# A macaron transformer layer on eight cores: weight tiles of the two quantized products loaded from ScalarE's and GpSimd's queues instead of SyncE's

## The chip, the cores and the metric

The kernel runs on the 8 cores of one Trainium2 chip. Every core runs the same program on its own share: two of the sixteen sequences of 2048 tokens, 4096 tokens in all. There is no traffic between cores. The metric is the device time in microseconds of the slowest core.

The engines have short names in the profile: PE is TensorE (matrix products), PEld its weight loads, DVE is VectorE, ACT is ScalarE, POOL is GpSimd, SP is SyncE. Each has its own stream of instructions, worked through in the order written, and they meet through semaphores. Transfers (DMA) are instructions in the streams of SP and POOL here; the bytes are moved by 16 DMA engines per core.

## The reference

One layer of a "macaron" transformer on x of 16 × 2048 × 1024: half a feed-forward block, an attention block, half a feed-forward block, each behind a layernorm and added to x.

```python
x = x + 0.5 * ffn(layernorm(x), w1, conv_w, conv_b, w2)
x = x + attn(layernorm(x), slope_rate, qkvu_w, qkvu_b, out_w, out_b, theta)
x = x + 0.5 * ffn(layernorm(x), w1, conv_w, conv_b, w2)

def act_quant(x):                      # per token, 8 bits
    scale = 127.0 / clip(max(abs(x), -1), 1e-5)
    return clip(round(x * scale), -128, 127) / scale
def weight_quant(w):                   # the whole matrix, to -1, 0, 1
    scale = 1.0 / clip(mean(abs(w)), 1e-5)
    return clip(round(w * scale), -1, 1) / scale
def ffn(x, w1, conv_w, conv_b, w2):
    h = act_quant(x) @ weight_quant(w1).T        # 1024 -> 4096
    h = silu(depthwise_conv1d(h, conv_w) + conv_b)   # 3 taps along the tokens
    return act_quant(h) @ weight_quant(w2).T     # 4096 -> 1024
```

The attention is linear in the tokens (no softmax): q and k pass a silu and a rotation to 256 features a head, and the product of q and k is scaled by a lower-triangular mask. It isn't touched by the change.

## The kernel before

**Layout.** Features lie on partitions (128 at a time) and tokens in columns. x is 8 chunks of 128 features, the hidden layer 32 chunks.

**Stages.** A preparation rounds w1 and w2 to -1, 0, 1 times their mean and writes them in bf16 to the DRAM tensors `wq1s` (1024 × 4096) and `wq2s` (4096 × 1024). Then come the first feed-forward block (`ffn`, stage "ffna", which also computes the second layernorm in `ln2_window` and stores it to `y2s`), the attention, its output product (`attn_out`, which already quantizes the input of the last block and stores it to `rq3`), and `ffn` again (stage "ffnc", which loads that input to `rp`).

**Windows of `ffn`.** A stage has ten windows: for each of the two sequences one of 511 tokens (kind 0), three of 512 (kind 1) and one of a single token (kind 2), since the convolution shifts the tokens by one. The tiles xa and xb hold x of the even and odd windows. In a window:

1. The first product (line 753), for kinds 0 and 1, in eight groups `cg` of four chunks of 128 hidden features. A group needs 1 MB of `wq1s`, 128 partitions × 8 rows of 512 bf16, in the tile wba (even groups) or wbb (odd). A chunk is eight matmuls into one of five PSUM banks, so one chunk of a group finds a free bank while the group before is still being convolved, and three don't. `conv_group` follows: ScalarE evicts each chunk into the tile ar2 (lines 492 and 497), VectorE adds the two other taps (508 to 549), and ScalarE applies silu to the four chunks (line 556), after VectorE's last instruction of the group. The banks count as free after silu.
2. `hidden_rows`: the largest absolute value of each token over all 4096 features (line 660).
3. `round_hidden_grouped`: POOL multiplies g by the scale (line 569, 32 instructions), and VectorE rounds it into Rh (line 582), four chunks behind it.
4. `prep_rp` for the next window: in ffna a layernorm and quantization on all engines (`ln_quant`); in ffnc one load of rp from SP.
5. The second product (line 793): eight output chunks `fc`, each of 32 matmuls, with 1 MB of `wq2s` each, 128 partitions × 32 rows of 128 bf16, in wba and wbb in turn.
6. The result goes to ar2 (line 802), x is added, POOL stores it (`xs1` or `y`), `ln2_window` in ffna; then SP loads x of the window after the next.

**What sets the order.** Nothing is reordered: each engine's list is what the code appends. `K.rec` appends an instruction with its waits, `K.dma` (line 66) a transfer. In `emit` (line 84) the waits of an instruction come as instructions of their own ahead of it (line 92). All transfers of SP count on the semaphore `ld`, all of POOL on `gd`, and each waits until the one before it on the same semaphore has landed, so a queue has one transfer in flight. Both weight loads are on SP, written at the head of their group or chunk (lines 741 and 784); they wait for the matmuls that last read the tile:

```python
                    vw = k.dma("sy", wb[:].rearrange("p (c t) -> p c t",
                                                     c=NCH),
                               _drv(wq1s)[:, :, cg * 512:(cg + 1) * 512],
                               wait=[("te", wb_free[id(wb)])])
```

SP's list in a window is thus: eight w1 loads, in ffnc the load of rp, eight w2 loads, the load of x. POOL's list is: 32 multiplications, the store of the result, in ffna the store of the layernorm.

Of the kernel before, what the change touches and what calls it, by code (L numbers as in the profile page):

```python
# [34 lines left out]
class K:  # L35

    SELF = {"te": "te", "ve": "ve", "sc": "sc", "gp": "gp"}

    def __init__(self, nc):
        self.nc = nc  # L40
        self.recs = {e: [] for e in ENGS}
        self.cnt = {k: 0 for k in ("ld", "gd", "te", "ve", "sc", "gp")}
        self.pend = {e: [] for e in ENGS}

    def rec(self, eng, fn, wait=None, inc=None, drain=False):
# [18 lines left out]
        return self.cnt.get(self.SELF.get(eng, eng), 0)  # L64

    def dma(self, eng, dst, src, wait=None, slow=False):
        sem = "ld" if eng == "sy" else "gd"
        prev = self.cnt[sem]
        self.cnt[sem] += 16
        out = self.cnt[sem]  # L70
        w = self.pend[eng] + list(wait or ())
        self.pend[eng] = []
        if prev > 0:
            w.append((sem, prev))
        self.recs[eng].append(
            (lambda e, d=dst, s=src, sl=slow: e.dma_start(
                d, s, allow_slow_non_contiguous=sl),
             tuple(w), sem))
        return out
# [4 lines left out]
    def emit(self, sems, eng, e):  # L84
        for fn, waits, inc in self.recs[eng]:
            dedup = {}
            for s, val in waits:
                if val > dedup.get(s, -1):
                    dedup[s] = val
            for s, val in dedup.items():  # L90
                if val > 0:
                    e.wait_ge(sems[s], val)
            inst = fn(e)
            if inc is not None:
                inst.then_inc(sems[inc], 16 if inc in ("ld", "gd") else 1)


def _drv(ap):
# [3 lines left out]
def build(phases=("prep", "ffna", "attn", "attno", "ffnc"), debug_out=None,  # L102
          taps=False):
    nc = bass.Bass("TRN2", target_bir_lowering=False)
    k = K(nc)
# [135 lines left out]
    for dst, src in [(identf, idn), (trib, tri), (qb, qbT), (ob, obT),  # L241
# [15 lines left out]
          wait=[("ld", vld0)], drain=True)  # L257
# [422 lines left out]
    def ffn(x_src, x1_dst, do_ln2, rq_src, wait0):  # L680
# [53 lines left out]
        for wi, (sqi, kind, t0, w) in enumerate(wins):  # L734
# [3 lines left out]
            if kind != 2:  # L738
                for cg in range(8):
                    wb = wba if cg % 2 == 0 else wbb  # L740
                    vw = k.dma("sy", wb[:].rearrange("p (c t) -> p c t",
                                                     c=NCH),
                               _drv(wq1s)[:, :, cg * 512:(cg + 1) * 512],
                               wait=[("te", wb_free[id(wb)])])
# [2 lines left out]
                    for cl in range(4):  # L747
# [3 lines left out]
                        for ic in range(NCH):  # L751
                            vt = k.rec("te", lambda e, ic=ic, cl=cl, hb=hb,
                                       wb=wb: e.matmul(  # L753
                                hb[:, 0:TT],
                                wb[:, ic * 512 + cl * 128:
                                   ic * 512 + cl * 128 + 128],
                                rp[:, ic * 512:(ic + 1) * 512],
                                start=(ic == 0), stop=(ic == NCH - 1)),
                                wait=[("ld", vw), v_rpq[wi],
                                      ("ve", pf["ve"]), ("sc", pf["sc"])]  # L760
                                if ic == 0 else None, inc="te")
                        vts.append(vt)
# [18 lines left out]
                prep_rp(nx, vpool)  # L781
            for fc in range(NCH):
                wb = wba if fc % 2 == 0 else wbb
                vw = k.dma("sy", wb[:, 0:4096].rearrange(
                    "p (c t) -> p c t", c=HCH),
                    _drv(wq2s)[:, :, fc * 128:(fc + 1) * 128],
                    wait=[("te", wb_free[id(wb)])])
# [3 lines left out]
                for hc in range(HCH):  # L791
# [2 lines left out]
                        ob_[:, 0:w], wb[:, hc * 128:(hc + 1) * 128],  # L794
                        Rh[:, hc * 512:hc * 512 + w],
                        start=(hc == 0), stop=(hc == HCH - 1)),
                        wait=[("ld", vw), ("ve", vR), ("ve", pf["ve"]),
                              ("sc", pf["sc"])]
                        if hc == 0 else None, inc="te")
                wb_free[id(wb)] = k.v("te")  # L800
# [493 lines left out]
    if last_stage != "ffnc":  # L1294
# [5 lines left out]
        for i in range(8):  # L1300
# [4 lines left out]
                  xa[:].rearrange("p (c t) -> p c t", c=1),  # L1305
                  wait=[("ld", vx)])

    fin = [("gd", k.v("gd")), ("ld", k.v("ld")), ("ve", k.v("ve")),
           ("sc", k.v("sc")), ("te", k.v("te"))]
    k.rec("sy", lambda e: e.nop(), wait=fin)  # L1310

    build._k = k
    with contextlib.ExitStack() as st:
        sems = {}
        for s in ("ld", "gd", "te", "ve", "sc", "gp"):
            sems[s] = st.enter_context(nc.semaphore("sem_" + s))
        blk = st.enter_context(nc.Block())
        blk.sync(lambda e: k.emit(sems, "sy", e))
# [64 lines left out]
```

## Time and profile before

| | us |
|---|---|
| median of 3 runs | 9123.07 |
| lowest and highest run | 9114.69, 9132.58 |
| the profiled execution's own time | 9132.69 |
| its span on the slowest core (core 3) | 9131.2 |
| spans of the 8 cores | 9069.0 to 9131.2 |
| mean granted TensorE clock, of full speed | 0.695 to 0.697 |
| busy: PE, DVE, ACT, POOL | 3804.1, 3720.8, 1208.8, 792.0 |

The profile is one execution, taken on the slowest core. The busy times don't add up to the span, since engines run beside each other. DMA engines are busy 16.4% of the time for SP's queue and 4.3% for POOL's. Lines such as L793 are lines of the kernel before; L76 is the line in `K.dma` that issues every transfer, so transfers are told apart by their tiles (`wba<-wq1s` is a load of a w1 tile into wba). "SPq" marks an issue in SP's own stream. Numbers at the end of a tile's name are left out, so `ar` is ar2, and `xs` is xs1 or xs2.

### The profile page before, as it was taken

To read this page: it belongs to the slowest core of one execution; us is meant where nothing else is said; L and a number is where in the kernel's file an instruction comes from. 1 tells how busy PE (TensorE), PEld (TensorE's weight loads), DVE (VectorE), ACT (ScalarE), POOL (GpSimd) and SP (SyncE) were. 2 spreads that over 40 slices of the span, in tenths; PEclk is the share of its full clock that TensorE was granted. 3 is DMA by queue.
4 is the path that set the end of the run, shared out by engine and by line. 5 is a ranking of instruction groups with operands and counts; after the bars stand their busy time and mean duration, and the time that the engine had idled before them with its cause. 6 is when DMAs were issued, how large, how long until landed. Compare 5 with 4: busy or idle time off the path is not lost.

```text
span 9131.2 us, 52910 instructions; the slowest of 8 cores (9069.0 to 9131.2 us)
## 1 busy us (share of the span) xinstructions
PE 3804.1 (42%) x15718; PEld 1576.6 (17%) x15718; DVE 3720.8 (41%) x6328; ACT 1208.8 (13%) x1870; POOL 792.0 (9%) x739
## 2 busy tenths in 40 slices
PE   0035264443536343455555553333353353353353
PEld 0011021111112111222222221110121121121121
DVE  4444535443453543122222224443524533434534
ACT  0021110202011120111111111110110110210210
POOL 0001101020110102000000000000101102101102
PEclk9967676666767676667766676665676676676676
DMA  3312031232213123200000001111132133132133
GB/s 135 114 37 69 28 88 38 59 69 74 68 30 83 32 69 79 50 6 5 5 5 5 5 18 47 46 53 67 32 88 78 32 83 86 48 97 62 35 92 79
DMA packets 886070, 501.71 MB, mean 55 GB/s; under 512 B 695682, under 2 KB 835266, under 8 KB 882594
## 3 DMA queue, kind: packets, MB, share of 16 engines
q1 hardware_dynamic: 831666, 403.94, 16.4%
q0 software_dynamic: 54128, 94.38, 4.3%
q8 instruction: 138, 2.26, 0.1%
q14 instruction: 138, 1.13, 0.0%
HBM read 424.89 MB, written 83.89 MB: 56 GB/s over the span
## 4 chain that ended last, share of the span: by engine, by line
DVE 36%; PE 36%; DMA 9%; ACT 8%; issue 6%; POOL 2%; another core or an unknown queue 1%; DVEq 1%; ACTq 0%; POOLq 0%; SPq 0%
DVE Rh L582 6%; DVE bca L660 5%; PE psA L793 5%; PE psB L793 4%; PE psA L947 3%; PE psD L393 3%; PE psA L753 3%; DVE ar L513 3%; DVE g L536 3%; PE psB L947 3%; ACT g L556 3%; PE psB L753 2%; PE psG L753 2%; PE psE L753 2%; POOL g L569 2%
## 5 line engine op out<-in xcount | busy, mean ns | idle before, releaser
L569 POOL TENSOR_TENSOR g<-g,hbc 128x512 f32<-128x512 f32 (+2 forms) x640 | 710.4, 1140 | 3275.6 <-DVE hbc L341 3254.9
L582 DVE TENSOR_SCALAR Rh<-g 128x512 bf16<-128x512 f32 (+2 forms) x640 | 650.8, 1078 | 116.8 <-POOL g L569 104.3
L793 PE MATMUL psA<-Rh,wba 128*128 128x512 bf16 (+2 forms) x2560 | 513.3, 357 | 218.7 <-DMA wba<-wq2s 173.0
L793 PE MATMUL psB<-Rh,wbb 128*128 128x512 bf16 (+2 forms) x2560 | 471.3, 338 | 75.5 <-DMA wbb<-wq2s 74.0
L660 DVE TENSOR_REDUCE bca<-g 128x512 f32<-128x16384 f32 (+2 forms) x20 | 440.8, 22039 | 47.8 <-ACT g L556 40.4
L338 PE MATMUL psC<-rows,onesr 1*128 1x512 f32 (+2 forms) x80 | 69.7, 965 | 877.9 <-DVE Rh L582 786.0
L556 ACT ACTIVATE g<-g 128x512 f32<-128x512 f32 (+1 forms) x512 | 279.8, 616 | 848.9 <-DVE hedge L549 848.8
L947 PE MATMUL psA<-y,wqh 128*128 128x512 bf16 x1024 | 287.9, 432 | 221.0 <-ACT cosf L898 79.2
L350 PE MATMUL psF<-identf,bca 128*128 128x128 f32 (+1 forms) x132 | 36.3, 426 | 796.9 <-DVE bca L660 666.4
L793 PEld LDWEIGHTS psA<-Rh,wba 128*128 128x128 bf16 x2560 | 223.7, 103 | 520.8 <-issue 313.3
L947 PE MATMUL psB<-y,wqh 128*128 128x512 bf16 x1024 | 263.5, 403 | 95.1 <-ACT silk L959 31.8
L753 PE MATMUL psA<-rp,wba 128*128 128x512 bf16 x384 | 151.6, 565 | 347.6 <-DMA wba<-wq1s 183.2
L980 DVE COPY vtm<-psT 128x512 bf16<-128x512 bf16 x64 | 27.2, 425 | 644.6 <-PE psT L975 607.8
L793 PEld LDWEIGHTS psB<-Rh,wbb 128*128 128x128 bf16 x2560 | 215.5, 99 | 322.0 <-issue 84.3
L802 DVE TENSOR_TENSOR ar<-psA,hbc 128x512 f32<-128x512 f32 (+2 forms) x80 | 46.8, 585 | 540.0 <-PE psB L793 351.1
L753 PE MATMUL psA<-rp,wbb 128*128 128x512 bf16 x512 | 153.5, 454 | 186.5 <-ACT g L556 186.5
L497 ACT ACTIVATE ar<-psA,cb,cw 128x512 f32<-128x512 f32 x84 | 65.3, 777 | 1081.1 <-PE psA L753 425.6
L802 DVE TENSOR_TENSOR ar<-psB,hbc 128x512 f32<-128x512 f32 (+2 forms) x80 | 46.8, 585 | 391.3 <-PE psB L793 220.7
L323 PE MATMUL psC<-rows,onesr 1*128 1x512 f32 (+2 forms) x120 | 92.3, 859 | 257.2 <-DVE rows L1224 127.0
L393 PE MATMUL psD<-ar,onesc 128*1 128x512 f32 (+2 forms) x288 | 129.5, 605 | 144.9 <-DMA xs<-ar 126.3
L753 PE MATMUL psG<-rp,wbb 128*128 128x512 bf16 x384 | 123.8, 480 | 145.9 <-ACT g L556 145.9
L753 PE MATMUL psB<-rp,wbb 128*128 128x512 bf16 x384 | 123.5, 479 | 144.8 <-ACT g L556 144.8
(290 smaller groups left out, 6608.1 us busy)
## 6 DMA issues: line engine op xcount, KB each, us to landing
wba<-wq2s SPq DMA_DIRECT2D x80, 1024.0 KB
wbb<-wq2s SPq DMA_DIRECT2D x80, 1024.0 KB
wba<-wq1s SPq DMA_DIRECT2D x64, 1024.0 KB
wbb<-wq1s SPq DMA_DIRECT2D x64, 1024.0 KB
xs<-ar POOLq DMA_DIRECT2D x14, 2048.0 KB, 14.0
wfull<-w1T SPq DMA_DIRECT2D x1, 16384.0 KB
wfull<-w2T SPq DMA_DIRECT2D x1, 16384.0 KB
x4a<-xs SPq DMA_DIRECT2D x8, 2048.0 KB
```

The source lines that it names most:

```text
L323: vt = k.rec("te", lambda e: e.matmul(psC[0:128, 0:w], onesr[0:1, :], row_ap, start=True, stop=True), wait=wait, inc="te")
L393: vt = k.rec("te", lambda e, ch=ch: e.matmul(psD[0:1, 0:w], ones[:, 0:1], src[:, ch * 512:ch * 512 + w], start=(ch == 0), stop=(ch == NCH ...
L513: e.scalar_tensor_tensor(scr(cl, 1, 512), hb[:, 0:511], cw1, scr(cl, 1, 512), ALU.mult, ALU.add), wait=wt, drain=(cl == 0))
L536: e.scalar_tensor_tensor(gv(2, 512), hb[:, 0:510], cw0, scr(cl, 2, 512), ALU.mult, ALU.add), drain=(cl == 0))
L556: vsil = k.rec("sc", lambda e, c=c, ncol=ncol: e.activation(g[:, c * 512:c * 512 + ncol], g[:, c * 512:c * 512 + ncol], AF.Silu), wait=[(" ...
L569: vpool = k.rec("gp", lambda e, hc=hc, w=w: e.tensor_tensor(g[:, hc * 512:hc * 512 + w], g[:, hc * 512:hc * 512 + w], hbc[:, 0:w], ALU.mul ...
L582: vR = k.rec("ve", lambda e, hc=hc, w=w: e.tensor_scalar(Rh[:, hc * 512:hc * 512 + w], g[:, hc * 512:hc * 512 + w], MAGIC, -MAGIC, ALU.add ...
L660: vv = k.rec("ve", lambda e: e.reduce_max(bca[:, 512:512 + w], gvv, AX.X, apply_absolute_value=True), wait=[("sc", vs)], inc="ve", drain=True)
L753: wb=wb: e.matmul(hb[:, 0:TT], wb[:, ic * 512 + cl * 128: ic * 512 + cl * 128 + 128], rp[:, ic * 512:(ic + 1) * 512], start=(ic == 0), sto ...
L793: e.matmul(ob_[:, 0:w], wb[:, hc * 128:(hc + 1) * 128], Rh[:, hc * 512:hc * 512 + w], start=(hc == 0), stop=(hc == HCH - 1)),
L802: k.rec("ve", lambda e, ob_=ob_, w=w, a2=a2: e.tensor_tensor(a2(0, w), ob_[:, 0:w], hbc[:, 512:512 + w], ALU.mult), wait=[("te", vt), ("ve ...
L947: e.matmul(pb[:, 0:512], wqh[:].rearrange("p (a c t) -> p a c t", a=4, c=NCH)[:, pi, ic], y2[:, ic * T + b * S + tb * 512: ic * T + b * S ...
```

## The change

`K.dma` gets a table of semaphores for four queues, with `sd` for transfers issued by ScalarE and `vd` for VectorE (no transfer uses `vd`). The w1 loads are issued by ScalarE (`"sc"`), the w2 loads by GpSimd (`"gp"`). The places in the code, tiles, shapes and tile waits stay. A w1 load now waits for the last w1 load on `sd`, a w2 load for the last transfer of POOL on `gd`; matmuls wait on `sd` and `gd` in place of `ld`. The last instruction waits for the new semaphores too.

```diff
+    DMASEM = {"sy": "ld", "gp": "gd", "sc": "sd", "ve": "vd"}
...
     def dma(self, eng, dst, src, wait=None, slow=False):
-        sem = "ld" if eng == "sy" else "gd"
+        sem = self.DMASEM[eng]
         prev = self.cnt[sem]
         self.cnt[sem] += 16
...
                     wb = wba if cg % 2 == 0 else wbb
-                    vw = k.dma("sy", wb[:].rearrange("p (c t) -> p c t",
+                    vw = k.dma("sc", wb[:].rearrange("p (c t) -> p c t",
                                                      c=NCH),
                                _drv(wq1s)[:, :, cg * 512:(cg + 1) * 512],
                                wait=[("te", wb_free[id(wb)])])
...
-                                wait=[("ld", vw), v_rpq[wi],
+                                wait=[("sd", vw), v_rpq[wi],
                                       ("ve", pf["ve"]), ("sc", pf["sc"])]
                                 if ic == 0 else None, inc="te")
...
                 wb = wba if fc % 2 == 0 else wbb
-                vw = k.dma("sy", wb[:, 0:4096].rearrange(
+                vw = k.dma("gp", wb[:, 0:4096].rearrange(
                     "p (c t) -> p c t", c=HCH),
                     _drv(wq2s)[:, :, fc * 128:(fc + 1) * 128],
                     wait=[("te", wb_free[id(wb)])])
...
-                        wait=[("ld", vw), ("ve", vR), ("ve", pf["ve"]),
+                        wait=[("gd", vw), ("ve", vR), ("ve", pf["ve"]),
                               ("sc", pf["sc"])]
                         if hc == 0 else None, inc="te")
```

ScalarE's list at the first groups of the first window, before (L492 evicts a chunk, L556 is silu, L460 and L463 end the quantization of the input):

```order
L460 ACTIVATE rows<-rows 1x512
L463 ACTIVATE rows<-rows 1x512
L492 ACTIVATE ar_85<-psA,cb,cw 128x511
L492 ACTIVATE ar_85<-psB,cb,cw 128x511
L492 ACTIVATE ar_85<-psE,cb,cw 128x511
L492 ACTIVATE ar_85<-psF,cb,cw 128x511
L556 ACTIVATE g<-g 128x511 x4
L492 ACTIVATE ar_85<-psG,cb,cw 128x511
```

and of the change (three lines further down in the code, so L495 is L492, L559 is L556, L79 issues transfers):

```order
L463 ACTIVATE rows<-rows 1x512
L466 ACTIVATE rows<-rows 1x512
L79 DMA wba<-wq1s 128x8x512
L495 ACTIVATE ar_85<-psA,cb,cw 128x511
L495 ACTIVATE ar_85<-psB,cb,cw 128x511
L495 ACTIVATE ar_85<-psE,cb,cw 128x511
L495 ACTIVATE ar_85<-psF,cb,cw 128x511
L559 ACTIVATE g<-g 128x511 x4
L79 DMA wbb<-wq1s 128x8x512
L495 ACTIVATE ar_85<-psG,cb,cw 128x511
```

The load of the second group stands behind the silu of the first, and so in every group after it.

POOL's list over the end of the first window and the start of the second, before:

```order
L569 TENSOR_TENSOR g<-g,hbc 128x511 x32
L76 DMA xs<-ar_85 128x8x511
L76 DMA y2s<-y2st 128x8x511
L569 TENSOR_TENSOR g<-g,hbc 128x512 x32
L76 DMA xs<-ar_85 128x8x512
```

and of the change:

```order
L572 TENSOR_TENSOR g<-g,hbc 128x511 x32
L79 DMA wba<-wq2s 128x32x128
L79 DMA wbb<-wq2s 128x32x128
L79 DMA wba<-wq2s 128x32x128
L79 DMA wbb<-wq2s 128x32x128
L79 DMA wba<-wq2s 128x32x128
L79 DMA wbb<-wq2s 128x32x128
L79 DMA wba<-wq2s 128x32x128
L79 DMA wbb<-wq2s 128x32x128
L79 DMA xs<-ar_85 128x8x511
```

All eight w2 loads stand behind the window's multiplications and ahead of the store of its result. SP's list at the same place, before (end of the second product of the first window, start of the second window):

```order
L76 DMA wba<-wq2s 128x32x128
L76 DMA wbb<-wq2s 128x32x128
L76 DMA xa<-xT 128x8x512
L76 DMA wba<-wq1s 128x8x512
L76 DMA wbb<-wq1s 128x8x512
```

and of the change, where the loads of x follow one another:

```order
L79 DMA wfull<-w1T 128x8x4096
L79 DMA wfull<-w2T 128x32x1024
L79 DMA xa<-xT 128x8x512
L79 DMA xb<-xT 128x8x512
L79 DMA xa<-xT 128x8x512
```

The w1 load no longer has the load of x ahead of it; what it has ahead is ScalarE's work of the window before.

## Rows read from the trace of the kernel before

**Rows 1.** The page: the chain that ended last, by engine, share of the span.
```profile
DVE 36%; PE 36%; DMA 9%; ACT 8%; issue 6%; POOL 2%; another core or an unknown queue 1%; DVEq 1%; ACTq 0%; POOLq 0%; SPq 0%
```

**Rows 2.** Waits, engine PE: who waited for whom, us in total, times, longest.
```profile
PE psA L753 <- ACT g L556: 331.0, 32, 21.3
...
PE psA L753 <- DMA wba<-wq1s: 183.2, 8, 54.2
```

**Rows 3.** Timeline, one w1 group in ffna: start us, us, instruction, [idle before <-releaser].
```profile
2904.52 3.57 PE L753 MATMUL psG<-rp,wba 128*128 128x512 bf16 x8 [9.36 <-ACT g L556]
...
2910.82 1.89 PE L753 MATMUL psB<-rp,wba 128*128 128x512 bf16 x8
...
2912.81 0.78 ACT L497 ACTIVATE ar<-psB,cb,cw 128x512 f32<-128x512 f32 x1 [0.95 <-PE psB L753]
...
2913.76 0.75 DVE L513 SCALAR_TENSOR_TENSOR ar<-psF,cw,ar 128x511 f32<-128x511 f32 x1 [11.71 <-ACT ar L497]
...
2921.46 2.19 ACT L556 ACTIVATE g<-g 128x512 f32<-128x512 f32 x4 [7.88 <-DVE hedge L549]
```

**Rows 4.** Timeline, SP's queue: a window of ffna, and the start of ffnc.
```profile
2874.20 0.36 SPq L76 DMA_DIRECT2D wba<-wq1s  x1
...
3006.09 0.36 SPq L76 DMA_DIRECT2D wbb<-wq2s  x1
...
6372.02 0.36 SPq L76 DMA_DIRECT2D wba<-wq1s  x1
6377.06 0.36 SPq L76 DMA_DIRECT2D wbb<-wq1s  x1
```

**Rows 5.** The page, costliest groups: silu; busy us, mean ns of one, idle before.
```profile
L556 ACT ACTIVATE g<-g 128x512 f32<-128x512 f32 (+1 forms) x512 | 279.8, 616 | 848.9 <-DVE hedge L549 848.8
```

**Rows 6.** Timeline, the start of a window of ffna.
```profile
2857.34 0.36 SPq L76 DMA_DIRECT2D wba<-wq1s  x1
...
2864.73 3.57 PE L753 MATMUL psA<-rp,wba 128*128 128x512 bf16 x8 [2.87 <-DMA wba<-wq1s]
```

**Rows 7.** Timeline, ffnc: from the first window's last multiplications to the second window's convolution.
```profile
6589.65 11.06 POOL L569 TENSOR_TENSOR g<-g,hbc 128x511 f32<-128x511 f32 x8
...
6634.98 7.07 PE L793 MATMUL psA<-Rh,wba 128*128 128x511 bf16 x32
...
6641.89 7.07 PE L793 MATMUL psB<-Rh,wbb 128*128 128x511 bf16 x32
...
6673.77 7.07 PE L793 MATMUL psB<-Rh,wbb 128*128 128x511 bf16 x32
...
6683.14 0.93 POOL L76 DMA_DIRECT2D y<-ar  x1 [82.44 <-DVE ar L809]
...
6702.52 3.56 PE L753 MATMUL psA<-rp,wba 128*128 128x512 bf16 x8 [21.68 <-DMA wba<-wq1s]
...
6712.30 0.75 DVE L513 SCALAR_TENSOR_TENSOR ar<-psA,cw,ar 128x511 f32<-128x511 f32 x1 [15.35 <-ACT ar L497]
```

**Rows 8.** Timeline, the last window of one column.
```profile
9080.89 5.92 POOL L569 TENSOR_TENSOR g<-g,hbc 128x1 f32<-128x1 f32 x32 [6.58 <-DVE hbc L341]
...
9118.73 0.99 PE L793 MATMUL psA<-Rh,wba 128*128 128x1 bf16 x32 [4.70 <-DMA wba<-wq2s]
...
9124.48 0.99 PE L793 MATMUL psB<-Rh,wbb 128*128 128x1 bf16 x32 [4.75 <-DMA wbb<-wq2s]
```

**Rows 9.** Groups by form, engine POOL, transfers: busy us, mean ns of an issue.
```profile
L76 POOL DMA_DIRECT2D wqh<-qwT x32 | 28.4, 888 | 1524.1 <-PE psB L947 1181.5 <-issue 206.7 <-DMA wqh<-qwT 132.2
...
L76 POOL DMA_DIRECT2D wq2s<-p1wq x8 | 6.0, 755 | 187.9 <-DVE p1wq L306 187.9
L76 POOL DMA_DIRECT2D wq1s<-p1wq x8 | 4.4, 555 | 199.4 <-DVE p1wq L306 199.4
```

**Rows 10.** The tile wqh: its loads from POOL, issue to landing.
```profile
DMA to landing us min/median/max: 4.4/4.6/32.4
```

**Rows 11.** The page, DMA issues: KB each, median us to landing.
```profile
y<-ar POOLq DMA_DIRECT2D x6, 2048.0 KB, 14.8
```

More of the change, by code:

```diff
@@ L41, in __init__ @@
         self.recs = {e: [] for e in ENGS}
-        self.cnt = {k: 0 for k in ("ld", "gd", "te", "ve", "sc", "gp")}
+        self.cnt = {k: 0 for k in ("ld", "gd", "sd", "vd", "te", "ve",
+                                   "sc", "gp")}
         self.pend = {e: [] for e in ENGS}
@@ L94, in emit @@
             if inc is not None:
-                inst.then_inc(sems[inc], 16 if inc in ("ld", "gd") else 1)
+                inst.then_inc(sems[inc], 16 if inc in ("ld", "gd", "sd", "vd") else 1)
 def _drv(ap):
@@ L1306, in build @@
                   wait=[("ld", vx)])
-    fin = [("gd", k.v("gd")), ("ld", k.v("ld")), ("ve", k.v("ve")),
-           ("sc", k.v("sc")), ("te", k.v("te"))]
+    fin = [("gd", k.v("gd")), ("ld", k.v("ld")), ("sd", k.v("sd")),
+           ("vd", k.v("vd")), ("ve", k.v("ve")), ("sc", k.v("sc")),
+           ("te", k.v("te"))]
     k.rec("sy", lambda e: e.nop(), wait=fin)
@@ L1314, in build @@
         sems = {}
-        for s in ("ld", "gd", "te", "ve", "sc", "gp"):
+        for s in ("ld", "gd", "sd", "vd", "te", "ve", "sc", "gp"):
             sems[s] = st.enter_context(nc.semaphore("sem_" + s))
```

## The prediction, made before the changed kernel ran

> **What bounds the kernel now.** I read the page's chain first: no engine holds it, vector and matrix work take 36% each, transfers 9% [rows 1]. So a change of transfer queues is worth what the few waits on transfers are worth, against any wait that it makes. The waits of the matrix engine come next: in the first product (line 753) one bank alone waits 331 us for ScalarE's silu, and 183 us in eight places for w1 tiles, the starts of windows [rows 2]. Then the timeline of one w1 group. Three chunks of eight matmuls run from 2904.52 to 2912.55 (the fourth ran before silu, in the spare bank); ScalarE evicts the last at 2912.81, VectorE convolves from 2913.76, silu starts at 2921.46 and takes 2.19 [rows 3]. That repeats every 18.84 us: (3006.09 − 2874.20)/7 [rows 4]. The w1 load costs nothing in it, since SP issues it when the group two back has left the tile, some 12 us before it is read.
>
> **Part 1: w1 loads behind silu.** A load now stands in ScalarE's stream behind the silu of the previous group. Its own conditions (tile free, load before landed) hold by then; what holds it is the place. The first silu waits for the last vector instruction of the convolution, so the load can't be issued before silu starts. The four silus take 2.19 together where each alone takes 0.616 [rows 5], so later ones are handed over while the first runs; I let the load go 0.3 us after silu's start (bounds: 0.1, and 2.2 if the queue has to empty). A load of 1 MB from wq1s took 5.04 us undisturbed (6372.02 to 6377.06, when the next load, which waits for it, was issued) [rows 4] and 7.39 from issue (2857.34) to first matmul beside stores [rows 6]. I take 5.2 plus 0.3 to the matmul, since nothing else of this core moves there. So matmuls start 5.8 after silu's start; before, they started 2.35 after it. That is +3.45. The chunk that ran in the spare bank during the convolution now waits too, so four chunks stand on the path where three did: +1.75 (the last ones are 1.73 apart, row 1.89 long) [rows 3]. Together +5.2 per group. Groups 2 to 8 of 16 windows: 112 × 5.2 = **+582**. Bounds: load 5.0 and issue at once, +4.8 (538); load 7.4, +7.1 (795); issue only after silu, +7.1 (795). The clock: the first chunk after a pause takes 3.57 and the last 1.89 [rows 3], the lower and the higher of the two levels. The pause grows from 9 to about 14 us; if all four stayed low they would take 13.6 instead of some 8.7, up to +4.9 per group (+550). I take nothing: after a pause of 21.68 the convolution began 9.8 us after the first matmul (6702.52 to 6712.30), which leaves 8.6 for four chunks [rows 7], so only the first was slow.
>
> **Part 2: w2 loads from POOL.** Each is 4096 rows of 256 bytes. No row shows POOL load such a shape, so its time L is bounded. From SP, in the last window, where nothing but loads is waited for, one follows the other in 5.75 (9118.73 to 9124.48) [rows 8]. POOL's issue takes longer than SP's 0.36, and grows with rows: 0.555 for 128 rows, 0.755 for 512, 0.888 for 1024 [rows 9], 0.25 to 0.58 ns per further row; 4096 rows give an estimate of 1.7 to 2.7. If packets start only after it, L is 5.75 − 0.36 + 1.7 to 2.7, 7.1 to 8.1. Low end 5.75. High end: POOL's 1024-row loads of 256 bytes land after 4.6 [rows 10], four of them 18.4. I take **L = 7.6**, near the issue rows, since the short qwT loads carry a cast and four fixed parts. Now each kind of window, against 6.91 for one chunk of 32 matmuls (6634.98 to 6641.89) [rows 7]:
> Stage ffna, six windows that prepare the next one: a whole layernorm and quantization stands between POOL's multiplies and the matmuls, so two loads are hidden, six are load-bound: 6 × 0.69 = 4.1, together +25.
> Four windows before a one-column window: matmuls start about 4 us after the multiplies (an estimate: the last rounding and the broadcast) and both tiles were there. Before: 4 + 1.7 for a slow first chunk + 8 × 6.91 = 61; now 8 L + 7.2 = 68. +7 each, +28.
> Stage ffnc, six windows: multiplies end at 6600.71, the last matmul chunk at 6680.84, 80.1 later, since the rp load and then the first w2 load stood in SP's queue [rows 7]. Now w2 starts at the multiplies' end beside rp (I add 4 for sharing): 8 L + 7.2 + 4 = 72. −8 each, −48.
> One-column windows: in the last of each stage matmuls end at 9125.47, 38.7 after the multiplies at 9086.81 [rows 8]; now 8 L + 1.3 = 62.1, +23 each; in the two middle ones the next window's work or the rp load hides most, +4 each. +54.
> Sum **+59**, and it moves by about 146 us per us of L (6×6 + 4×8 + 6×8 + 30).
> What SP no longer carries costs nothing or gains: its 0.36 per issue was hidden.
>
> **Part 3: window starts.** In ffnc, SP loaded x (2 MB) before the next w1 tile, and the convolution started at 6712.30 [rows 7]. Now the w1 load stands behind nothing on ScalarE but its tile's last reader and lands before the w2 matmuls end. Next in line is the store of ar from POOL at 6683.14, since the evictions write ar: 14.8 to landing [rows 11], 6697.9, plus four evictions of 0.78 and 0.6 of hand-overs: 6701.7. −10.5, in five windows −53; and −5 at the stage's start, where w1 followed rp. In ffna the second layernorm's ScalarE steps hold the load until about when SP issued it (2857.34): 0. Sum **−58**.
>
> **The skill.** VectorE rounds Rh until some 2 us after POOL's last multiply in ffnc, just when POOL would issue the first w2 load. The Trainium skill, SBUF — State Buffer, section "SBUF: two separate sides", says that a DMA from GpSimd can't get its descriptors written while VectorE runs in a two-port mode, and the same DMA from SP or ACT isn't held. By this rule the first load is about 2 us later, 8 × 2 = 16 us; no row of before has POOL issue beside such an operation, and the sum has nothing for it.
>
> **Sum.** 582 + 59 − 58 = +583 on the profiled execution's 9132.7 (span 9131.2): 9715.7, say **9715**. It stands 10 us above the median of the runs shown, at the upper end of their spread, so I leave it.
>
> **Rivals.**
> A: POOL generates short rows slowly. For it: POOL's issue is over twice SP's at 1024 rows and grows; 5 us a piece for a quarter MB. Against: the growth flattens. With L = 12, 4.4 × 146 = +642: 10360. The mark is a chunk spacing of 12 in line 793 instead of 6.91.
> B: the ScalarE queue empties before a DMA issues, or the loads take 7.4. +1.9 × 112 = +213: 9930. For it: loads took 7 beside other traffic. Against: 5.04, and silus overlap.
> C, faster: the load slips past the waiting silu. Then it is issued as the last eviction is handed over, 8.6 us before silu, and a load of 5.2 is there in time: part 1 is 0. If also L is at most 6.9, part 2 is 59 − 102 = −43, and with part 3 the sum is −101: 9030. With L = 7.6 it is +1, 9134, no change. It decides at the queue: the load must leave more than 3 us before silu starts. For it: ScalarE hands instructions over early, as the silus show. Against: the wait is an instruction of its own in the emitted stream and stands ahead of the silu, so what comes behind it would have to overtake a wait. The Trainium skill, Perfetto Trace Analysis, section "DVE / Act Engine Instruction (TENSOR_ADD, Activation, etc)", has an instruction pushed into a wait queue while the sequencer goes on to the next; by this rule C holds, and no run here shows it yet.
> D: nothing changes, because all three queues share the same 16 engines and only issue time moves. The Trainium skill, DMA: Bandwidth & Descriptors, section "Issuing engines are not separate DMA queues", says that issuing from several engines saves only the time to issue. By it the gain is at most 288 × 0.36 = 104 us of SP's time, which lies hidden: 9130. Against it: the place in a stream changes too.
>
> **Chances.** Forecast (up to L of 9.5) 0.60, A 0.17, B 0.13, C faster 0.05, C or D without change 0.03, something else slower 0.02. A measurement of this kernel tells 0.2% (18 us) from no change, so faster 0.05, same 0.03, slower 0.92. Range: down to 9540 (group +4.8, L = 6.7: 538 − 72 − 58 = +408); up to 10200, which holds B, its sum with L = 9 (+213 + 204 on the forecast: 10130), and the near part of A.
>
> **What will show it.** The SP queue has no w1 or w2 load; ScalarE's w1 loads start within 0.5 us after a silu's start and line 753 waits for wq1s in each of 112 groups, where it waited for silu; groups repeat every 24 us instead of 18.84; chunks of line 793 are 7 to 8.5 apart and wait for wq2s; in ffnc x loads stand beside w1 loads and the first eviction waits for the y store. The forecast is wrong if groups still repeat in 19 us (C), or if line 793's chunks are over 10 apart (A), or if loads are issued over 2 us after silu's start (B).

## The result, and the profile after

The changed kernel takes 9763.6 us (median of 8 runs, 9758.6 to 9781.9), the kernel before 9123.8 (8 runs, 9114.7 to 9134.4). The ratio is 1.0703, with a 95% interval of 1.0691 to 1.0715. The forecast was 9715, with a range of 9540 to 10200. The profiled execution took 9753.0 us, its slowest core 9751.3, against a span of 9131.2 before: 620 us more.

Lines are 3 higher than before (line 753 is now 756, 793 is 796, 556 is 559). The page's chain, by engine, to hold against [rows 1]:

```profile
DVE 31%; PE 30%; DMA 19%; issue 6%; ACT 6%; POOL 5%; another core or an unknown queue 1%; DVEq 1%; ACTq 0%; POOLq 0%; SPq 0%
```

Transfers went from 9% to 19% of a longer chain. The waits of the matrix engine, us in total, times and longest:

```profile
PE psG L756 <- DMA wbb<-wq1s: 331.0, 16, 33.7
...
PE psB L756 <- DMA wba<-wq1s: 227.5, 16, 14.8
PE psE L756 <- DMA wbb<-wq1s: 227.1, 16, 14.7
PE psF L756 <- DMA wbb<-wq1s: 227.1, 16, 14.9
PE psA L756 <- DMA wbb<-wq1s: 226.9, 16, 14.9
PE psF L756 <- DMA wba<-wq1s: 226.1, 16, 14.7
PE psG L756 <- DMA wba<-wq1s: 226.1, 16, 14.7
```

Seven pairs of bank and tile, 16 windows: these are the 112 groups behind a window's first. Before, ScalarE's silu ended this wait [rows 2]; now the load does in every one. One group in the timeline (start us, us), as [rows 3]:

```profile
3153.11 0.63 ACT L559 ACTIVATE g<-g 128x512 f32<-128x512 f32 x1
3153.22 0.37 ACTq L79 DMA_DIRECT2D wbb<-wq1s  x1
3153.65 1.66 ACT L559 ACTIVATE g<-g 128x512 f32<-128x512 f32 x3
3159.00 3.53 PE L756 MATMUL psG<-rp,wbb 128*128 128x512 bf16 x8 [15.93 <-DMA wbb<-wq1s]
```

The load leaves 0.11 us after the first silu starts, while three more silus are still to run, and the matmuls start 5.89 after that silu (5.78 after the load). This is the first silu of a window. Over all 112 groups and all cores the load leaves 0.05 to 0.50 us after silu's start, 0.21 in the middle, and the matmuls start 5.7 after it. The loads of this window, to hold against the SP queue in [rows 4]:

```profile
3153.22 0.37 ACTq L79 DMA_DIRECT2D wbb<-wq1s  x1
...
3295.38 0.37 ACTq L79 DMA_DIRECT2D wbb<-wq1s  x1
```

Six groups lie between: (3295.38 − 3153.22)/6 = 23.69 us each, against 18.84. These are two single windows of 512 columns. From silu to silu, the mean of all 112 groups on all eight cores is 18.30 us before and 23.42 after, 5.12 more (windows of 511 columns repeat faster than those of 512, before and after).

The last one-column window, where [rows 8] had 5.75 us between chunks:

```profile
9696.07 1.69 POOL L79 DMA_DIRECT2D wba<-wq2s  x1 [6.04 <-PE psB L796]
9704.05 0.99 PE L796 MATMUL psA<-Rh,wba 128*128 128x1 bf16 x32 [7.17 <-DMA wba<-wq2s]
9704.41 1.68 POOL L79 DMA_DIRECT2D wbb<-wq2s  x1 [6.65 <-PE psA L796]
...
9736.54 1.68 POOL L79 DMA_DIRECT2D wbb<-wq2s  x1 [6.29 <-PE psA L796]
9744.34 0.99 PE L796 MATMUL psB<-Rh,wbb 128*128 128x1 bf16 x32 [7.00 <-DMA wbb<-wq2s]
```

From the issue of one load to that of the next: (9736.54 − 9696.07)/5 = 8.1 us.

The start of the second window of ffnc, as in [rows 7]:

```profile
7066.24 7.07 PE L796 MATMUL psB<-Rh,wbb 128*128 128x511 bf16 x32 [1.11 <-DVE ar L805]
7073.14 1.89 PE L756 MATMUL psA<-rp,wba 128*128 128x512 bf16 x8
7075.10 0.36 SPq L79 DMA_DIRECT2D xa<-xs  x1
...
7075.62 0.89 POOL L79 DMA_DIRECT2D y<-ar  x1 [15.67 <-DVE ar L812]
...
7092.73 0.17 DVE L709 COPY xedge<-xa 128x8 f32<-128x8 f32 x1 [17.77 <-DMA xa<-xs]
7093.06 0.78 ACT L500 ACTIVATE ar<-psA,cb,cw 128x512 f32<-128x512 f32 x1 [142.07 <-DVE xedge L709]
...
7096.02 0.75 DVE L516 SCALAR_TENSOR_TENSOR ar<-psA,cw,ar 128x511 f32<-128x511 f32 x1 [3.12 <-ACT ar L500]
```

The w1 tile is there when the w2 matmuls end, and the matrix engine goes on without a gap. But the convolution starts only 22.7 us later (before: 6712.30 − 6680.84 = 31.5), since the eviction waits for a copy by VectorE, and the copy for the x load.

**Where the 620 us are.** The table splits every window at the first and last matmul of each product. Figures are the middle of six cores whose matmul records are complete. "Start" runs from the last w2 matmul to the next window's first w1 matmul. e3 to e10 are experiments below.

| us | before | after | e3 | e4 | e10 |
|---|---|---|---|---|---|
| ffna, third window: start | 31.1 | 35.6 | 35.6 | 34.1 | 31.1 |
| ffna, second window: w1 | 142.3 | 175.7 | 142.2 | 142.2 | 141.4 |
| ffna, second window: w2 | 63.5 | 69.5 | 69.0 | 63.8 | 64.0 |
| ffnc, second window: start and w1 | 164.9 | 188.3 | 154.5 | 153.4 | 148.6 |
| same: last w1 to first w2 matmul | 110.8 | 102.5 | 102.5 | 111.0 | 98.2 |
| same: w2 | 59.0 | 65.3 | 67.1 | 58.4 | 57.7 |
| ffnc, fourth window: last w1 to first w2 | 98.2 | 102.1 | 102.2 | 98.2 | 98.2 |
| last one-column window, both parts | 59.6 | 82.0 | 83.0 | 59.7 | 62.3 |

Over all 20 windows: w1 +621, starts −94, gaps between w1 and w2 −14, w2 +158, the rest −13, together +658 on these cores. The slowest core moves by less (620), because before, core 3 stood 42 us above the middle core (9131.2 against 9089), and after, the slowest stands 5 above it. This is no accident of one execution: in 27 further ones of the kernel before, the slowest core stood some 29 us above the median core (a median), in nine of the changed kernel 12.

### The profile page after: what moved, and what is told of

It is laid out like the page before. It is cut to its first block, busy times and chain, and to the rows that moved or that the text cites. A ratio compares the mean times of both kernels' runs of the same rounds, so it can differ in the third digit from the quotient of the medians.

```text
span 9751.3 us, 53166 instructions; the slowest of 8 cores (9737.7 to 9751.3 us)
## 1 busy us (share of the span) xinstructions
PE 3793.3 (39%) x15718; PEld 1568.6 (16%) x15718; DVE 3743.3 (38%) x6328; ACT 1212.0 (12%) x1870; POOL 1061.6 (11%) x899
## 4 chain that ended last, share of the span: by engine, by line
DVE 31%; PE 30%; DMA 19%; issue 6%; ACT 6%; POOL 5%; another core or an unknown queue 1%; DVEq 1%; ACTq 0%; POOLq 0%; SPq 0%
DMA wba<-wq2s 5%; POOL g L572 5%; DVE bca L663 5%; DMA wbb<-wq2s 4%; DMA wbb<-wq1s 3%; PE psD L396 3%; PE psA L950 3%; DVE ar L516 3%; DMA wba<-wq1s 3%; DVE g L539 3%; PE psB L950 3%; DVE Rh L585 3%; PE psA L756 2%; PE psG L756 2%; PE psB L756 2%
## 5 line engine op out<-in xcount | busy, mean ns | idle before, releaser
L341 PE MATMUL psC<-rows,onesr 1*128 1x512 f32 (+2 forms) x80 | 69.7, 965 | 895.8 <-DVE Rh L585 803.7
L559 ACT ACTIVATE g<-g 128x512 f32<-128x512 f32 (+1 forms) x512 | 280.3, 618 | 848.1 <-DVE hedge L552 847.9
L756 PE MATMUL psB<-rp,wba 128*128 128x512 bf16 x512 | 152.0, 450 | 230.0 <-DMA wba<-wq1s 227.5
L79 POOL DMA_DIRECT2D wba<-wq2s x80 | 135.7, 1696 | 760.0 <-PE psB L796 605.9
L756 PE MATMUL psF<-rp,wbb 128*128 128x512 bf16 x384 | 125.8, 486 | 227.1 <-DMA wbb<-wq1s 227.1
L756 PE MATMUL psG<-rp,wba 128*128 128x512 bf16 x384 | 125.5, 485 | 226.1 <-DMA wba<-wq1s 226.1
L516 DVE SCALAR_TENSOR_TENSOR ar<-psG,cw,ar 128x511 f32<-128x511 f32 x72 | 53.7, 746 | 401.2 <-ACT ar L500 401.2
```

Of the source, the lines that this page charges most:

```text
L79: (lambda e, d=dst, s=src, sl=slow: e.dma_start(d, s, allow_slow_non_contiguous=sl), tuple(w), sem))
L516: e.scalar_tensor_tensor(scr(cl, 1, 512), hb[:, 0:511], cw1, scr(cl, 1, 512), ALU.mult, ALU.add), wait=wt, drain=(cl == 0))
L559: vsil = k.rec("sc", lambda e, c=c, ncol=ncol: e.activation(g[:, c * 512:c * 512 + ncol], g[:, c * 512:c * 512 + ncol], AF.Silu), wait=[(" ...
L756: wb=wb: e.matmul(hb[:, 0:TT], wb[:, ic * 512 + cl * 128: ic * 512 + cl * 128 + 128], rp[:, ic * 512:(ic + 1) * 512], start=(ic == 0), sto ...
```

## The experiments

Ratios are to the kernel before, run on the same chip; x% of 9124 gives microseconds.

### e1 and e2: one half of the change each

```diff
 e1 (w1 on ScalarE, w2 stays on SP)
-vw = k.dma("gp", wb[:, 0:4096]...      # w2
+vw = k.dma("sy", wb[:, 0:4096]...
 e2 (w2 on POOL, w1 stays on SP)
-vw = k.dma("sc", wb[:]...              # w1
+vw = k.dma("sy", wb[:]...
```

> Only the w1 loads are moved to ScalarE's queue; the w2 loads stay on SP, behind the x and rq loads as before. Theory (the cost is the load that waits for the silu to start): the groups take 23.7 instead of 18.84 us, 112 x 4.85 = +543, and the window starts give back about 58, so 9124 + 485 = about 9610, with TensorE waiting at L756 for the load in every group. Rival (the two weight streams on ScalarE and POOL slow each other, so the loss is in having both moved): well under half of the 640 us lost is left, below 9440.

> Only the w2 loads are moved to POOL's queue; the w1 loads stay on SP, two buffers ahead, but behind the x load. Theory: group period stays 18.8 us; what is left is the slower stream of w2, 8.0 us from load to load instead of 5.75, behind POOL's multiplications: 640 - 485 = about +155 in all if the parts add, of it 117 from the prediction's own sum with L = 8.0, so 9240 to 9280. Rival (the parts do not add: w2 on POOL is hidden, or the loss in the windows with a preparation came from the w1 loads): 9124 within 20 us.

Measured: e1 1.0536 (1.0505 to 1.0568), +489 us where 485 was expected. e2 1.0119 (1.0097 to 1.0142), +109: above nothing, but below the 155 and near the 117. The sum is +598 of 641; the interval of that sum is about ±37, so the ratios leave open whether 43 us belong to both together. The phases of the table's method speak against it: w1 grew by 622 us in e1 and by 621 with both moved, w2 by 156 in e2 and by 158 with both. In e1 the matrix engine has the same waits as in the changed kernel:

```profile
PE psG L756 <- DMA wbb<-wq1s: 307.0, 16, 30.5
...
PE psF L756 <- DMA wbb<-wq1s: 228.4, 16, 15.1
PE psA L756 <- DMA wbb<-wq1s: 225.9, 16, 14.8
PE psB L756 <- DMA wba<-wq1s: 225.8, 16, 15.0
```

Three quarters of the loss come with the w1 loads alone.

### e3 and e4: the w1 load one group earlier in the same stream

```diff
+def w1load(cg): ... k.dma("sc", ...wq1s cg..., wait=[("te", wb_free[id(wb)])])
-vw = k.dma("sc", ... cg ...)           # ahead of group cg's matmuls
+if cg == 0: vws = [w1load(0), w1load(1)]
+vw = vws[cg]
 conv_group(cg, ...)                    # ends in group cg's silu
+if cg + 2 < 8: vws.append(w1load(cg + 2))
 e4 also: w2 back on SP
```

> The changed kernel, but each w1 load stands one group earlier in ScalarE's stream: two loads at the window's start, then that of group cg+2 behind group cg's silu, which leaves it a whole group period. w2 stays on POOL. Theory (place in the stream is the cost, not the queue): the group period returns to 18.8 to 19 us, TensorE no longer waits for a w1 load, and 540 us are given back: about 9220. Rival (loads started by ScalarE are themselves slower, or their issue holds up the silus): the period stays above 21 us and the time above 9450.

> As the run before with w2 back on SP: w1 one group earlier on ScalarE, w2 on SP. Theory: neither the late issue nor POOL's slower stream is left, and the window start no longer waits for the x load that stood ahead of w1 on SP: before minus 58, about 9065. Rival (the window starts are set by the x load itself, not by the order on SP, or w1 loads issued beside the x load slow it): 9124 within 20 us. Rival on the other side (the issue of a load costs ScalarE some 0.4 us in each of 128 groups on the chain of waits): 9175.

Measured: e3 1.0069 (1.0047 to 1.0092), which is 9187 on the scale of 9124 (expected 9220). e4 0.9926 (0.9898 to 0.9953), −67 us (expected −58). Of e3 the timeline and the transfers (KB each, median us to landing):

```profile
3000.18 0.63 ACT L559 ACTIVATE g<-g 128x512 f32<-128x512 f32 x1 [7.88 <-DVE hedge L552]
3000.39 0.37 ACTq L79 DMA_DIRECT2D wbb<-wq1s  x1
```

```profile
wba<-wq1s ACTq DMA_DIRECT2D x64, 1024.0 KB, 5.1
wbb<-wq1s ACTq DMA_DIRECT2D x64, 1024.0 KB, 5.2
```

Same queue, same issue 0.2 us behind a silu's start, same 5.1 us. But the load is for the group after the next, the wait is for silu again (one of its lines),

```profile
PE psG L761 <- ACT g L559: 290.3, 32, 9.7
```

and the w1 phase is back at 142 us (table). So the queue is not what costs; the place in ScalarE's stream, one group too late, is. The feared price of issuing from ScalarE does not show.

### e8: half the bytes in the late place

```diff
-vw = k.dma("sc", wb[:]...(c=8), wq1s[:, :, cg * 512:...])
+nl = 8 if wi == 0 else 4
+vw = k.dma("sc", wb[:, 0:nl * 512]...(c=nl), wq1s[:, 0:nl, cg * 512:...])
```

> The changed kernel with w1 loads of half the bytes (four of the eight row blocks; the other half of the tile keeps old numbers) in all windows but the first of each stage; the place in ScalarE's stream is as in the changed kernel. Theory (what a group loses is the load's duration on the chain of waits): the load lands in about 3.0 instead of 5.1 us and 7 x 14 = 98 groups get 2.1 shorter, 205 us less: ratio 1.047. Rival (the loss is fixed: the pause lowers the clock, or the queue's start-up is most of the load): less than 80 us less, ratio above 1.061.

Measured: 1.0491 (1.0474 to 1.0507), 193 us less than the changed kernel. The load, of half the KB:

```profile
wba<-wq1s ACTq DMA_DIRECT2D x56, 512.0 KB, 3.4
```

It lands 1.7 us earlier (3.0 had been expected, 2.1 earlier), and the w1 phase of seven groups fell from 175.7 to 164.2 in the second window: 1.64 per group. Over all 98 groups, silu to silu, it is 1.71, 168 us. The starts of ffna, where a window's first load stands on the path, gave 12 more; the other 13 are no more than the intervals of the two ratios allow. Load time is lost one to one, and the fixed-loss rival is out. Half a load takes 3.4 and a whole one 5.1; on a straight line through these two, an estimate, 1.7 would not depend on the bytes.

### e5: two w2 loads in flight on POOL

```diff
 on e3: w2s = ("gd", "vd")
-k.dma("gp", ... wq2s fc ...)           # waits until the load before landed
+k.dma("gp", ... wq2s fc ..., sem=w2s[fc % 2])
```

> w1 one group ahead on ScalarE and w2 on POOL, as in the run e3, but the w2 loads count on two semaphores in turn, so that a load needs no longer wait for the one before it to land. Theory (POOL's stream is slow because issue 1.7 and landing 5.8 follow one another, one load at a time): in full windows the chunks go from 8.0 to about 7.3 apart, w2 phases from 65.5 to about 60, in the one-column windows two loads are in flight and the phase falls from 57 to about 42: 110 us less than e3, ratio to before about 0.995. Rival (POOL's queue moves a load of short rows no faster than one in 8 us whatever is waited for): ratio 1.007 as in e3.

Measured: 0.9996 (0.9987 to 1.0006), 67 us less than e3 instead of 110. The one-column windows gained as expected (last w2 phase 57.7 to 37.2), the full windows nothing (ffnc, second window 67.1 and 65.3, others up to 68). The timeline of a full window says why:

```profile
7007.93 7.07 PE L804 MATMUL psB<-Rh,wbb 128*128 128x512 bf16 x32
7008.70 1.68 POOL L79 DMA_DIRECT2D wba<-wq2s  x1 [14.88 <-PE psB L804]
7015.78 1.68 POOL L79 DMA_DIRECT2D wbb<-wq2s  x1 [5.40 <-PE psB L804]
7018.12 7.07 PE L804 MATMUL psA<-Rh,wba 128*128 128x512 bf16 x32 [3.12 <-DMA wba<-wq2s]
7025.02 7.07 PE L804 MATMUL psB<-Rh,wbb 128*128 128x512 bf16 x32
```

A tile is released when a chunk ends, the load goes 0.8 us after the next chunk's first matmul and its data are used 9.4 us after that. Two tiles allow no more: a pair of chunks takes 7034.68 − 7018.12 = 16.6 us, 8.3 per chunk. My 7.3 had left out the release and the first wait, and had the load no longer than when it ran alone.

```profile
7034.68 7.07 PE L804 MATMUL psA<-Rh,wba 128*128 128x512 bf16 x32 [2.59 <-DMA wba<-wq2s]
```

### e11: w2 on ScalarE

```diff
 on e4
-vw = k.dma("sy", wb[:, 0:4096]...      # w2
+vw = k.dma("sc", wb[:, 0:4096]...
```

> As e4, with the w2 loads on ScalarE's queue too (w1 one group ahead). It tells POOL's slow stream from the order on SP. Theory: w2 chunks 7 us apart as from SP (w2 phases 58 us, 42 in the last one-column window), and no rq load stands ahead of them: the first w2 matmul of six windows of stage ffnc comes 8 to 11 us earlier, ratio about 0.986 against 0.9926. Rival (three engines are needed because one engine's issue is the limit, or the loads wait behind the preparation's activations in stage ffna): 0.9926 or above.

Measured: 0.9855 (0.9841 to 0.987), as expected. The same w2 load, first as the changed kernel issues it, then as e11 does:

```profile
wba<-wq2s POOLq DMA_DIRECT2D x80, 1024.0 KB, 7.5
```

```profile
wba<-wq2s ACTq DMA_DIRECT2D x80, 1024.0 KB, 6.1
```

Nearly all of the 1.4 us between them is the issue: 1.69 on POOL, 0.37 on ScalarE. The w2 phases are back at 57.8 us, and the gap ahead of them is 98.6 instead of 111 in the second window of ffnc, because the rq load no longer stands ahead of w2. In e3 no rq load stands ahead of w2 either, so the 2.1% between it and e11 (1.0069 against 0.9855) are POOL's: the slower issue, and the place behind its multiplications (gap 102.5 against 98.6). One part of the expectation failed. The last one-column window was to have a w2 phase of 42 us and has 48.3; both its parts take 74 us, 59.6 before. Before, two w2 tiles were there when its matmuls began; in e11 the first load leaves beside the 2 MB store of y, and the second, which waits for it, only 12.8 us later (8973.17 and 8985.92 in the trace).

### e6, e7, e9, e10: what bounds the starts, and a better version

```diff
 e6 on e4: VectorE's copy xedge<-x recorded behind the window's rounding
 e7 on e6: w1load(0) of the next window recorded ahead of ln2_window
 e9 on e7: in ffnc  xload wait += [("gd", st8["x1gd"])]     # the y store
 e10 on e9: in ffnc the rp load recorded right behind the last w1 matmul,
-            wait=[te w1te, ve now, gd now]
+            wait=[te w1te]
```

> As the run e4 (w1 ahead on ScalarE, w2 on SP), but VectorE's copy of the last x column, which waits for the x load and stands ahead of the next window's convolution, is recorded behind that window's rounding. Theory (the copy holds the window start in stage ffnc only until the y store would): convolution starts some 3 us earlier in five or six windows, 15 us in all, ratio 0.991 against 0.9926. Rival (the copy alone is what holds, the store is done): 8 us earlier in six windows, ratio 0.987. Rival (nothing: x load and store end together): 0.9926.

> As e6, and the first w1 load of the next window stands in ScalarE's stream ahead of the second layernorm's activations, not behind them. Theory: the 3.5 us that each window start of stage ffna has lost by the move (33.5 to 35.6 us from the last w2 matmul to the first w1 matmul, against 30 to 31) come back, 7 windows, 25 us: ratio 0.003 below e6. Rival (the loss is from contention with the y2 store or the x load): unchanged from e6.

> As e7, and in stage ffnc the x load on SP waits until the y store of the window before has landed. Theory (the window start of stage ffnc waits for the y store, which takes 19.9 us because the 2 MB x load runs beside it): the store lands in 13 to 15 us, five or six starts are 5 us earlier, 30 us in all: ratio 0.983 against 0.9865. Rival (the store takes as long alone): 0.9865. Rival (the x load now runs beside the w1 loads and delays them past their slack): above 0.9865.

> As e9, and in stage ffnc the load of the next window's rq is issued on SP as soon as the last w1 matmul has read rp, not behind the rounding, so that it no longer stands ahead of the first w2 load. Theory (the rq load is what lies between the rounding and the first w2 matmul): from the last w1 matmul to the first w2 matmul 98 us instead of 110, as in the windows where no rq load follows, six windows, 70 us less: ratio 0.975. Rival (the w2 load is early enough and VectorE's last rounding sets the start): as e9.

Measured: e6 0.9881 (0.9866 to 0.9896); e7 0.9865 (0.9841 to 0.9888); e9 0.9843 (0.9828 to 0.9857); e10 0.9755 (0.9739 to 0.9772), 224 us less than before and the best of all.

e6 came out near its second ratio (0.987), but not by that reason. The starts in ffnc gained some 1.5 us (153.4 to 152.0 in the second window), less than either theory had: in e4 the store had landed only 0.2 to 2.9 us before the first eviction, so little was held by the copy alone (4 to 7 us before it in the one start behind the one-column window). The one-column window in the middle of ffnc gained 9 (98.2 to 89.0), which no theory had: in e4 VectorE's work for it stood behind the copy and started 17 us late. These and the rest of its 41 us are hardly more than the two intervals allow. The start now waits for the store:

```profile
6990.78 0.36 SPq L79 DMA_DIRECT2D xb<-xs  x1
...
6991.73 0.93 POOL L79 DMA_DIRECT2D y<-ar  x1 [79.20 <-issue]
7011.65 0.78 ACT L500 ACTIVATE ar<-psA,cb,cw 128x512 f32<-128x512 f32 x1 [146.72 <-DMA y<-ar]
```

x load and y store run side by side, and the store ends 20 us after its start. e9 parts them. Its stores, beside those of e6 (median of the six full ones on each run's slowest core):

```profile
y<-ar POOLq DMA_DIRECT2D x6, 2048.0 KB, 13.0
```

```profile
y<-ar POOLq DMA_DIRECT2D x6, 2048.0 KB, 17.1
```

Such a median mixes unlike places and differs between cores: e7, from which e9 differs by the parting alone, has 15.2 on its slowest core, and e10, where the two are parted too, 16.0. At one and the same place the difference is clear: at the start of the second window of ffnc the store takes 13.6 to 17.5 us in e7 and 9.3 to 12.6 in e9, over the cores. The second window's start and w1 went from 153.5 to 147.5. The totals of e7 (interval 0.9841 to 0.9888) don't part it from e6 or e9 by themselves; the table's stage does: starts in ffna 30 to 33 instead of 33 to 35.6, and 8.4 instead of 20.3 in the first window of the second sequence. e10 closes the gap ahead of w2 in ffnc from 110.7 to 98.2, six times 12.5 = 75 us of the 80 that the ratios give.

## Why the prediction was right, and where its sum was not

The sum was +583: 582 for the groups, +59 for w2, −58 for the starts. On the middle core the three are +573 (112 × 5.12), +144 (w2 phases, and gaps between w1 and w2) and −43 (from the last w2 matmul to the first vector instruction of the next convolution), the rest −16, +658 together. So the largest term was right in mechanism and size, and the second was 85 too small. Part of the closeness of the total is luck: the time is that of the slowest core, whose surplus over the middle one shrank with the change (42 to 5 us in the profiled executions), which no term had.

**Part 1, the place.** "Can't be issued before silu starts" held in each of 112 groups, and e3 shows the place to be all of it. Issue was at 0.21 (taken 0.3, bound 0.1). The load took 5.1 (taken 5.2). From silu's start to the matmuls it is 5.7 in the middle of the groups (5.8 forecast) and was 2.33 (2.35), so the late start costs 3.4. The other 1.7 of the 5.12 per group are the spare bank's chunk, 1.75 in the sum. The 4.85 between the single windows of 18.84 and 23.69 would put that chunk at 1.5; those windows aren't a like pair. The rule "the cost is the load's duration" is confirmed from another side by e8. The clock was rightly left at nothing: line 756's chunks of eight matmuls begin with 3.53 us now and 3.57 before [rows 3], and the durations of all its matmuls add up to 1866 us on the profiled core, 1877 before. The granted clock, averaged over the span, is 0.683 against 0.696, a share of low and high level in a span with more pauses.

**Part 2, w2 from POOL.** The issue was 1.69, the low end of the 1.7 to 2.7 that I had from [rows 9] (whose steepest slope is 0.52 ns per row, not the 0.58 that I wrote). Yet the spacing was 8.1, not 7.6. What failed is that L was built from one spacing of SP minus its issue, 5.39, plus POOL's. 7.5 to landing and 0.5 until the next load is issued make 8.0 to 8.1. With 146 us per us of L, 0.45 more is 66 of the 85 us missed. Kind by kind, from the phases of the 20 windows:

| | forecast | measured |
|---|---|---|
| six windows of ffna with a preparation | +25 | +42 |
| four before a one-column window | +28 | +45 |
| six of ffnc with an rq load | −48 | −6 |
| four one-column windows | +54 | +63 |

The third line fails in a second way. Its "before", 80.1 us from multiplications to the last chunk [rows 7], is of core 3, the slowest. On it, from the last w1 matmul of this window (before, the timeline)

```profile
6505.96 1.89 PE L753 MATMUL psB<-rp,wbb 128*128 128x512 bf16 x8
```

to the last of w2, 173.0 passed (6507.85 to 6680.84); on the middle core 166.6. The slow core had 6 us of its own there, which I counted as a gain, and the other five such windows of it look alike (4 to 8 us above the middle core). After the change the window takes 165.9 on the middle core: nothing was to be had.

By the rule of the Trainium skill, SBUF — State Buffer, section "SBUF: two separate sides" (a running two-port VectorE operation keeps GpSimd's descriptors from being written, since whichever of the two engines starts first has the shared ports for its whole instruction), the first load of each window was to be 2 us later, 16 us in all. The changed kernel has the case, a load that POOL issues 3 us before VectorE's roundings end:

```profile
8063.97 9.70 DVE L585 TENSOR_SCALAR Rh<-g 128x512 bf16<-128x512 f32 x9
8070.72 1.72 POOL L79 DMA_DIRECT2D wba<-wq2s  x1
...
8078.47 9.98 PE L796 MATMUL psA<-Rh,wba 128*128 128x512 bf16 x32 [2.61 <-DMA wba<-wq2s]
```

Issue 1.72 against 1.68, and 7.75 to its matmuls, as for the loads that nothing runs beside: the load wasn't held. VectorE was. Its rounding that runs beside the issue takes 1.51 us, and the three behind it, when POOL is quiet, 1.08 together:

```profile
8072.59 1.08 DVE L585 TENSOR_SCALAR Rh<-g 128x512 bf16<-128x512 f32 x3
```

POOL's issue starts first here, and VectorE waits: the trace agrees with the rule in this direction. The price is 1.1 us in each of 16 windows, paid by the matmul that waits for the last rounding, first before, then after (us in total, times, longest):

```profile
PE psC L338 <- DVE Rh L582: 786.0, 20, 47.8
```

```profile
PE psC L341 <- DVE Rh L585: 803.7, 20, 48.9
```

In every run it goes with who issues w2: 786 where SP or ScalarE does (e1, e4, e6, e7, e9, e10, e11), 804 where POOL does (e2, e3, e8), and 822 in e5, where POOL issues two loads in a row. So there are 18 us of waiting, but the load causes it and does not suffer it. How much of it the time pays isn't shown.

**Part 3, starts.** In ffnc −10.5 was forecast for each of five starts, with the y store next in line. On the middle core the convolution starts 10.3 to 12.8 us earlier there, and 3 to 3.5 earlier in the other two, for which nothing was forecast; 65 in all. The name of the next wait was right in four of the seven starts: before the third and fourth windows the first eviction waits for the store on all six cores, as here,

```profile
7455.00 0.78 ACT L500 ACTIVATE ar<-psA,cb,cw 128x512 f32<-128x512 f32 x1 [145.00 <-DMA y<-ar]
```

and in the second windows (on five of six cores) and behind the one-column window it is the x load with VectorE's copy behind it, which the forecast had not looked at; the store had landed 0.2 to 2.4 us before. The 14.8 of [rows 11] is a median over unlike places: ahead of the third windows the store took 16.4 to 20.6 us before and 16.3 to 21.9 after. That an x load runs beside it is not new: before, too, it was issued 0.5 us ahead of the store (6682.63 and 6683.14 in the trace of before). In ffna I wrote that the load would be issued "about when SP issued it": wrong. The first load stands behind the second layernorm's activations:

```profile
3127.89 0.63 ACT L389 ACTIVATE rows<-rows 1x512 f32<-1x512 f32 x1
3128.01 0.37 ACTq L79 DMA_DIRECT2D wba<-wq1s  x1
...
3133.64 3.57 PE L756 MATMUL psA<-rp,wba 128*128 128x512 bf16 x8 [2.94 <-DMA wba<-wq1s]
```

The first matmuls of six of the seven starts of ffna are 3.5 to 4.5 us later, and the convolutions of the seven 21 us later together, where the sum had 0; e7, which moves the load ahead of those activations, brings it back.

**The rivals.** A (L = 12): spacing 8.1. B (queue empties, loads of 7.4): issue at 0.2, landing 5.1. C (the load slips past a waiting silu) is the one with a lesson in it: in the same rows the load does pass three silus that are handed over but not run, and does not pass the wait ahead of the first. So the wait queue of the Trainium skill, Perfetto Trace Analysis, section "DVE / Act Engine Instruction (TENSOR_ADD, Activation, etc)", is seen at work only behind the wait; the wait stands in the stream as an instruction of its own and holds all that follows. D (nothing changes) fails with 620 us; its true part is e11: both weight streams on one engine did better than on two engines, one of them POOL (e3).

## What to carry to other kernels

A transfer moved to another engine's queue inherits everything that stands ahead of it in that engine's stream. Before the move, ask which wait is the last one ahead of it, and when that falls; if the answer is "just before the data are used", record the load one step earlier. Here this one line of order was worth 5.9% of the time, and the queue as such did not show: the load takes 5.1 us from ScalarE and took 5.04 from SP [rows 4]. And read a term from the middle core as well as from the slowest, and over all windows rather than in one: the page is of the slowest core, and its surplus isn't yours to win.

## What the runs showed of the hardware

- POOL's issue of a load of 4096 rows takes 1.69 us, of 1024 rows 0.888 [rows 9], 0.26 ns per further row; SP's 0.36 and ScalarE's 0.37 for the weight tiles of both products. With POOL's issue the w2 load lands in 7.5 against 6.1 from ScalarE.
- A load of w1 lands in 5.1 us, half of its bytes in 3.4 (e8); by a straight line through the two, an estimate, 1.7 us don't shrink with the bytes.
- A 2 MB store takes longer beside a 2 MB load: 13.6 to 17.5 us in e7 and 9.3 to 12.6 in e9, at the same place, over the cores.
- A load behind silus in ScalarE's stream leaves 0.05 to 0.5 us after the first of them starts, not after the last.
- VectorE's rounding (tensor_scalar, f32 to bf16, 128x512) takes 1.51 us beside POOL's issue of a load and 0.4 when POOL is quiet; the issue is no longer for it (1.72 against 1.68).
